# A graph network kernel: new instruction order on all engines, and the RMS scale spread by transposition

**Profile.** The page is one execution under the profiler, slowest core; times in us unless marked ns, Lnnn a source line. Parts: engine busy times, 40 slices in busy tenths (PEclk is TensorE's granted clock), DMA queues, the critical chain, the costliest instruction groups (busy, mean ns, idle before and its releaser), DMA issues.

```text
span 1294.5 us, 26946 instructions
## 1 busy us (share of the span) xinstructions
PE 1226.0 (95%) x8668; PEld 1129.9 (87%) x8668; DVE 1145.1 (88%) x3106; ACT 843.0 (65%) x1734; POOL 616.4 (48%) x686
## 2 busy tenths in 40 slices
PE   2999999999999999999999999999999999999665
PEld 2988999999999999999999999999999999998555
DVE  6588999999999999999999999999999999988763
ACT  1556667677676766777667676766767767676442
POOL 4344445544544455455445545544555454444421
PEclk9999999999999999999999999999999999999877
DMA  4010001111100011111001111100011100000000
GB/s 150 1 50 25 9 26 34 34 34 34 34 16 19 34 33 34 34 34 34 9 26 34 34 34 34 34 10 26 34 34 34 33 34 26 4 23 17 9 9 17
DMA packets 19289, 38.29 MB, mean 30 GB/s; under 512 B 2256, under 2 KB 2256, under 8 KB 19024
## 3 DMA queue, kind: packets, MB, share of 16 engines
q1 hardware_dynamic: 19152, 36.57, 8.4%
HBM read 28.18 MB, written 8.39 MB: 28 GB/s over the span
## 4 chain that ended last, share of the span: by engine, by line
PE 83%; DVE 9%; issue 5%; ACT 1%; DMA 1%; POOL 0%; DVEq 0%; SPq 0%; POOLq 0%; ACTq 0%
PE bank L372 23%; PE bank L384 18%; PE bank L385 17%; PE bank L386 17%; PE bank L378 4%; PE bank L592 2%; DVE perceptron L1161 2%; PE bank L667 1%; DVE hom L1137 1%; DVE h0n L973 1%; DVE silu L1172 1%; DMA rows<-in_rows_dram 1%; DVE hom L1132 1%; DVE norm_stats L961 1%; DVE mix L1154 1%
## 5 line engine op out<-in xcount | busy, mean ns | idle before, releaser
L1358 POOL TENSOR_TENSOR h_less_n<-h,candidate 128x512 f32<-128x512 f32 x32 | 41.1, 1286 | 329.6 <-ACT candidate L918 329.6
L384 PE MATMUL bank<-c_hi,weights_hi 128*128 128x256 f32 (+1 forms) x544 | 163.6, 301 | 0.0
L386 PE MATMUL bank<-c_hi,weights_lo 128*128 128x256 f32 (+1 forms) x544 | 156.5, 288 | 0.0
L385 PE MATMUL bank<-c_lo,weights_hi 128*128 128x256 f32 (+1 forms) x544 | 156.1, 287 | 0.0
L372 PEld LDWEIGHTS bank<-weights,silu 128*128 128x128 f32 x1024 | 127.5, 200 | 24.8 <-DVE silu L1172 22.2
L372 PE MATMUL bank<-weights,silu 128*128 128x128 f32 x1024 | 133.8, 287 | 9.1 <-DVE silu L1172 7.7
L1275 POOL TENSOR_TENSOR norm_scale<-norm_scale,minus_half 128x4 f32<-128x4 f32 x128 | 133.9, 1046 | 10.7
L1333 POOL TENSOR_TENSOR rms_scale<-mean_square,minus_half 128x4 f32<-128x4 f32 x32 | 33.3, 1041 | 216.7 <-DVE mean_square L1101 216.7
L384 PEld LDWEIGHTS bank<-c_hi,weights_hi 128*128 128x128 f32 x544 | 103.7, 191 | 0.4 <-issue 0.3
L385 PEld LDWEIGHTS bank<-c_lo,weights_hi 128*128 128x128 f32 x544 | 103.2, 190 | 0.1
L386 PEld LDWEIGHTS bank<-c_hi,weights_lo 128*128 128x128 f32 x544 | 103.1, 190 | 0.0
(11 more groups left out here) (225 smaller groups left out, 4344.0 us busy)
## 6 DMA issues: line engine op xcount, KB each, us to landing
x_in<-in_x_dram SPq DMA_DIRECT2D x32, 256.0 KB, 2.7
adj<-in_adj_dram SPq DMA_DIRECT2D x32, 256.0 KB, 3.0
adj_rows<-in_adj_rows_dram SPq DMA_DIRECT2D x32, 256.0 KB, 3.7
out_dram<-result SPq DMA_DIRECT2D x32, 256.0 KB, 2.0
perceptron<-in_split_dram SPq DMA_DIRECT2D x1, 1088.0 KB, 10.2
perceptron<-in_split_dram SPq DMA_DIRECT2D x1, 944.0 KB, 5.2
weights<-in_weights_dram SPq DMA_DIRECT2D x1, 640.0 KB, 6.3
rows<-in_rows_dram SPq DMA_DIRECT2D x1, 256.0 KB, 7.9
```

The costliest lines, as they stand in the source:

```text
L384: pe.matmul(out, a_hi, hi, start=start, stop=False, skip_group_check=True)
L385: pe.matmul(out, a_hi, lo, start=False, stop=False, skip_group_check=True)
L386: return pe.matmul(out, a_lo, hi, start=False, stop=stop, skip_group_check=True)
L1358: pool.tensor_tensor(h_less_n[:, :, :], h0[g % 2][:, :, :], candidate[:, :, :], ALU.subtract).then_inc(h_less_n_ready, 1)
```

**Old kernel.**

- median time (three runs): 1298.65 us
- profiled execution: 1296.33 us
- its span: 1294.5 us
- PE busy: 1226.0 us (95%)
- PEld (weight loads) busy: 1129.9 us (87%)
- DVE busy: 1145.1 us (88%)
- ACT busy: 843.0 us (65%)
- POOL busy: 616.4 us (48%)

**Computes.**

```python
def reference(x, adj, ...):
    h = relu(layernorm(x)); x = x + L0(h, adj)   # conv1, 17-tap conv2, exp(-dist) * adj messages, GRU
    h = relu(layernorm(x)); x = x + L1(h, adj)   # degree-normed hom, het, gate, elu
    h = relu(layernorm(x)); x = x + L2(h, adj)   # inner layer norm, adj @ h @ W_rel + h @ W_root
    h = relu(layernorm(x)); x = x + L3(h, adj)   # (eps*h + adj@h) @ W1 + b1, rmsnorm, silu, @ W2
    return x

def _rmsnorm(h, w, eps=1e-6):
    return h * rsqrt(mean(square(h), axis=-1, keepdims=True) + eps) * w
```

**Patch.** The loop keeps its 32 groups, but every engine gets a new order of the same pieces of work, with lags of -1 to 9 in place of 0 to 5: each engine counts its own lags, and TensorE now has groups of six successive lags (4 to 9) in one turn. Tiles move to other PSUM banks, and semaphores are renamed and merged. Besides the order:

- the scale column is spread by `transpose` of the column read with stride zero, in place of a matmul with the identity;
- `hom` is one fused operation for each graph (four) in place of a multiplication and a subtraction of the whole tile;
- the first 32 rows of `left` move from VectorE to ScalarE, and the sum for the degree from VectorE to GpSimd;
- `h0_lo` and `h1_lo` are made from PSUM with a fused relu;
- GpSimd splits the conv2 weights ahead of its loop, not inside the turn of the first group's stage A1 (which came after that group's first scale).

```diff
-LAG = {"N": 0, "A1": 1, "A2": 2, "B1": 3, "B2": 4, "C": 5}
-TURNS = GROUPS + LAG["C"]
+FIRST_TURN, LAST_LAG = -1, 10
...
+    def back(self, lag):
+        return Group(self.n - lag)
...
-    for t in range(TURNS):
-        turn(Turn(t))
+    for n in range(FIRST_TURN, GROUPS + LAST_LAG):
+        turn(Turn(n))
...
 @block.tensor
+            def spread(out, columns):
+                for b in range(PER):
+                    last = pe.transpose(out[:, b, :], columns[:, b:b + 1].to_broadcast([P, P]), identity[:, :])
+                return last
...
-                    per_graph(bank[0], lambda b: rms_scale[:, b:b + 1].to_broadcast([P, P]),
-                              lambda b: identity[:, :]).then_inc(rms_wide_done, 1)
...
+                g = t.back(9)
+                if g.real:
+                    pe.wait_ge(nmp_lo_ready, g.upto(-3))
+                    split_product(bank[3][:, :, :], "W1", 2 * P, agg_hi[:, :, :], agg_lo[:, :, :]).then_inc(hidden_done, 1)
...
+                g = t.back(8)
+                if g.real:
+                    split_product(bank[5][:, :, :], "W1", 0 * P, agg_hi[:, :, :], agg_lo[:, :, :]).then_inc(hidden_done, 1)
+                    pe.wait_ge(message_summed, g.upto(-4))
+                    split_product(bank[7][:, :, :], "W1", 3 * P, agg_hi[:, :, :], agg_lo[:, :, :]).then_inc(hidden_done, 1)
+                g = t.back(4)
+                if g.real:
+                    if g.past(2): pe.wait_ge(gate_summed, g.upto(2))
+                    split_product(bank[6][0:96, :, :], "se", 0, h0_hi[g % 2][:, :, :], h0_lo[g % 2][:, :, :], width=96).then_inc(se_done, 1)
+                g = t.back(6)
+                if g.real:
+                    pe.wait_ge(f_hom_0_ready, g.upto())
+                    per_graph(bank[1], lambda b: adj[g % 4][:, b, :], lambda b: f_hom[:, b, :]).then_inc(hom_done, 1)
+                g = t.back(8)
+                if g.real:
+                    pe.wait_ge(h2_col_ready, g.upto(-1))
+                    pe.wait_ge(rms_scale_ready, g.upto())
+                    spread(bank[4], rms_scale).then_inc(wide_done, 1)
+                g = t.back(7)
+                if g.real:
+                    pe.wait_ge(f_het_1_ready, g.upto(-1))
+                    pe.wait_ge(h2_col_lo_ready, g.upto())
+                    two_products(bank[2], h2_col_hi, h2_col_lo, rel_root_hi, rel_root_lo, 0).then_inc(rel_root_done, 1)
+                    if g.past(1): pe.wait_ge(hid_ready, g.steps(1, 4, 1))
+                    two_products(bank[5], h2_col_hi, h2_col_lo, rel_root_hi, rel_root_lo, 2).then_inc(rel_root_done, 1)
+                g = t.back(5)
+                if g.real:
+                    pe.wait_ge(message_summed, g.upto(-1))
+                    if g.past(3): pe.wait_ge(hid_ready, g.steps(2, 4, 3))
+                    split_product(bank[7][:, :, :], "hh", 0 * P, h0_hi[g % 2][:, :, :], h0_lo[g % 2][:, :, :], stop=False)
...
 @block.scalar
+                    act.activation(left[0:32, :, :], bank[6][0:32, :, :], ACT.Identity, bias=twice_se[0:32, :], scale=2.0)
...
 @block.vector
-                    dve.tensor_scalar(left[0:32, :, :], bank[7][0:32, :, :], column("se", 32), 2.0,
-                                      ALU.add, ALU.mult).then_inc(left_ready, 1)
...
-                    dve.tensor_tensor(hom[:, :, :], bank[1][:, :, :], scale, ALU.mult).then_inc(hom_ready, 1)
...
-                    dve.tensor_tensor(hom[:, :, :], hom[:, :, :], f_het[:, :, :], ALU.subtract).then_inc(difference_ready, 1)
...
+                    for b in range(PER):
+                        last = dve.scalar_tensor_tensor(out=hom[:, b, :], in0=bank[1][:, b, :], scalar=deg_scale[:, b:b + 1],
+                                                        in1=f_het[:, b, :], op0=ALU.mult, op1=ALU.subtract)
+                    last.then_inc(difference_ready, 1)
...
-                    dve.tensor_scalar(degree[:, :], row_sum[:, :], DEG_EPS, None, ALU.add).then_inc(degree_ready, 1)
...
 @block.gpsimd
+            split_conv2()
+
             def turn(t):
-                if t.A1.first: split_conv2()
...
+                    pool.tensor_scalar(deg_scale[:, :], row_sum[:, :], DEG_EPS, None, ALU.add).then_inc(degree_ready, 1)
...
```

More of the change, by code:

```diff
@@ L508, in turn @@
-                g = t.A2
+                    per_graph(bank[3], lambda b: h3[:, b, :], lambda b: adj_eps[:, b, :]).then_inc(agg_done, 1)
+                g = t.back(9)
                 if g.real:
-                    pair_conv_taps(range(2, 3))
+                    pe.wait_ge(silu_ready, g.steps(2, 4))
+                    per_graph(bank[1], lambda b: silu[2][:, b, :], lambda b: weight("W2", P, 2 * P), start=False, stop=False)
+                g = t.back(5)
+                if g.real:
+                    pe.wait_ge(odd_conv_ready, g.upto())
+                    per_graph(bank[4], lambda b: left[:, b, :], lambda b: right[:, b, :]).then_inc(dist_done, 1)
@@ new lines, in turn @@
+                g = t.back(9)
+                if g.real:
+                    pe.wait_ge(silu_ready, g.steps(3, 4))
+                    per_graph(bank[1], lambda b: silu[3][:, b, :], lambda b: weight("W2", P, 3 * P), start=False, stop=True)
+                g = t.back(4)
+                if g.real:
+                    pe.wait_ge(h0n_ready, g.upto())
+                    turned(bank[7], h0n).then_inc(h0_turned, 1)
+                g = t.back(5)
+                if g.real:
+                    pair_conv_taps(by_parity(bank[5]), range(3, 6))
+                    if g.first: pe.wait_ge(pool_setup, CONV2_READY)
+                    pair_conv_taps(by_parity(bank[5]), range(0, 3))
+                    even_conv_taps(by_parity(bank[5]), range(3, 6))
+                    pair_conv_taps(by_parity(bank[5]), range(6, 9)).then_inc(conv2_done, 1)
@@ L575, in turn @@
+                g = t.back(8)
+                if g.real:
+                    pe.wait_ge(square_ready, g.upto())
+                    for b in range(PER):
+                        last = pe.matmul(bank[0][:, 0, b:b + 1], square[:, b, :], ones[:, 0:1], start=True, stop=True,
+                                         skip_group_check=True)
+                    last.then_inc(square_summed, 1)
+                g = t.back(6)
                 if g.real:
                     pe.wait_ge(h1_ready, g.upto())
-                    pe.wait_ge(h1_lo_ready, g.upto())
@@ new lines, in turn @@
+                g = t.back(5)
+                if g.real:
+                    dve.scalar_tensor_tensor(out=elu_pos[:, :, :], in0=mix[:, :, :], scalar=0.0, in1=x1[:, :, :],
+                                             op0=ALU.max, op1=ALU.add)
+                g = t.back(6)
+                if g.real:
+                    dve.wait_ge(x3_ready, g.upto())
+                    for b in range(PER):
+                        last = dve.bn_stats(norm3.stats[:, b, :], x3[:, b, :])
+                    last.then_inc(norm3_moments_steps, 1)
@@ L1227, in turn @@
-                g = t.B1
+                    dve.scalar_tensor_tensor(out=x2[:, :, :], in0=elu_neg[:, :, :], scalar=-1.0, in1=elu_pos[:, :, :],
+                                             op0=ALU.add, op1=ALU.add).then_inc(x2_ready, 1)
+                g = t.back(1)
+                if g.real:
+                    dve.wait_ge(x_loaded[g % 4], g.transfers(4))
+                    if g.past(1): dve.wait_ge(norm0_moments_steps, g.steps(2, 2, 1))
+                    for b in range(PER):
+                        last = dve.bn_stats(norm0.stats[:, b, :], x_in[g % 4][:, b, :])
+                    last.then_inc(norm0_moments_steps, 1)
@@ L1228, in turn @@
+                g = t.back(7)
+                if g.real:
+                    dve.tensor_tensor(hidden[3][:, :, :], hidden[3][:, :, :], rms_wide[:, :, :], ALU.mult).then_inc(scaled_ready, 1)
+                g = t.back(5)
                 if g.real:
                     dve.wait_ge(x2_ready, g.upto())
[L1230 to L1231 removed]
+                    for b in range(PER):
+                        last = dve.bn_stats(norm2.stats[:, b, :], x2[:, b, :])
+                    last.then_inc(norm2_moments_steps, 1)
@@ L1232, in turn @@
+                g = t.back(6)
                 if g.real:
+                    dve.wait_ge(norm3_scale_steps, g.steps(2, 2))
+                    dve.scalar_tensor_tensor(out=norm3_bias[:, :], in0=norm3.moments[:, :, 0], scalar=-1.0, in1=norm3.scale[:, :],
+                                             op0=ALU.mult, op1=ALU.mult).then_inc(bias3_ready, 1)
+                g = t.back(5)
+                if g.real:
+                    dve.wait_ge(norm2_moments_steps, g.steps(1, 2))
+                    dve.sem_inc(dve_held, 1)
+                    for b in range(PER):
+                        last = dve.bn_aggr(norm2.moments[:, b, :], norm2.stats[:, b, :])
+                    last.then_inc(norm2_moments_steps, 1)
@@ new lines, in turn @@
+                if g.real:
+                    dve.wait_ge(norm0_scale_steps, g.steps(2, 2))
```

(74 more changed lines are left out.)

1145 lines of the change are left out of this document (456 added, 689 removed).

**Estimate beforehand.** The prediction took TensorE's matmul work to bound the steady part. From 1298.65 us it took 14.4 for the transposition and added 3 for the start and 4 for thin turns: 1291 us, range 1276 to 1325 us.

**Outcome.** The kernel now needs 4.3% less time.

| | before | after |
|---|---|---|
| median time | 1298.2 us (1296.71 to 1299.07, 4 runs) | 1241.64 us (1241.46 to 1242.19, 4 runs) |
| ratio | | 0.9566, 95% interval 0.955 to 0.9583 |
| span of the profiled execution | 1294.5 us | 1239.9 us |

What follows compares the result with a forecast made beforehand.

Steps and rivals of the forecast that it cites:

- 7 us of loss: Outside the steady turns: about 3 us lost at the start and 4 us for one more thin turn at each end.
- TensorE fills 299.67 of 300 us, so it sets the turn: Steady part: TensorE's matmuls, at the full granted clock, set the turn of 37.5 us; 32 groups take about 1200 us.
- The lighter VectorE is off the path and only adds slack: Steady part: fusing hom and moving left and degree off VectorE, busy 281.91 of 300 us, saves no time.
- The transposition saves 0.45 us a turn, 14.4 us, as long as the stride-zero operand costs nothing: Scale's spread on TensorE: 4.8 us in eight turns replaces the fp32 matmul's 8.4, saving 14.4 us over 32 turns.
- With no idle time on TensorE, a new order alone cannot shorten the turns: Steady part: reordering can only keep or lose the turns of 37.5 us; less matmul work can shorten them.
- The start costs 3 us and one more thin turn at each end costs 4 us: Start: weight split first adds 1.06 us and most of a normalisation, about 3 us; TensorE's extra lag adds 4 us.
- The way to the slower side: Steady turns: bank reuses make TensorE wait 1.2 us a turn, 38 us in all, about 1329 us; slower chance 0.28.

**Why the prediction was wrong about the size.**

The direction was right; the predicted 1291 us lies far above the measured 1241.64. The main cause of the gain is the new order together with the lighter VectorE, and not the saved matmul work alone: the changed kernel with the fp32 matmul put back for the spread still took 1257.87 us, against 1298.2 before. So 40 of the 56.6 us come without the transposition, and the prediction had put these parts at 7 us of loss. In the steady turns the new order leaves out pauses of TensorE's, half a us in every turn, in which it waited for VectorE; at the end it brings the last group through in 31 us less.

**"TensorE fills 299.67 of 300 us, so it sets the turn": this step failed.** It was half of the truth. The old turn (one pass of the loop) of 37.4 us was the length of a loop through two engines, VectorE from `agg_lo` (the low part of the last layer's aggregation) to `silu` (the input of the output product), and TensorE from the output product to the next `agg`. With only the transposition put into the old kernel, TensorE's busy time fell to 296.01 us of 300, a wait of 0.5 us a turn for `silu` came up, and the time was 1299.18 us against 1297.98: no gain. The mark was in the old trace: VectorE had 281.91 of 300 us, in each turn it waited 0.9 us for the input of `agg_lo`, where the loop closes, and TensorE's weight loads waited in each turn for `silu` (0.5 us) and ahead of the gram product, which needs `agg_lo` (0.4 us). The Trainium skill, page "Perfetto Trace Analysis", section "Identifying the Most-Contended Engine", warns that TensorE's matmul busy share is no good measure of how near it is to its limit, as pipelined matmuls look smaller in a trace, and goes by the share of the peak arithmetic and by the weight-load share in its place. The trace agrees that the busy share misleads: it was 299.67 of 300 with those waits in it, and weight loads were 276.96. What settled it was the kernel with that one part changed.

**"The lighter VectorE is off the path and only adds slack": this step failed.** With the old order kept, the transposition and a lighter VectorE (fused `hom`, part of `left` on ScalarE) took 1282.37 us against 1296.53, and the turn went from 37.43 to 36.96 us. The transposition alone had gained nothing, so the lighter VectorE is on the path. What it is worth alone was not run.

**"The transposition saves 0.45 us a turn, 14.4 us, as long as the stride-zero operand costs nothing": this held, in the new order.** The spread took 4.8 us in eight turns, as long as the ordinary transposition, and putting the fp32 matmul back cost 16.2 us. The Trainium skill, page "TensorE: Matmul & The Clock Gate", section "Terms", calls the fp32 transpose mode four times faster. Here four transpositions took 0.60 us where the eight matmul pieces of four products took 1.05, a factor of 1.75; piece by piece they start 0.11 us apart, four against eight, which makes 2. The measurement decides.

**"With no idle time on TensorE, a new order alone cannot shorten the turns": this step failed.** TensorE did have time to lose. With the old matmul in the new order the turn is 37.0 us, 0.43 less, with the same matmuls and 299.79 of 300 us busy. Read from the start of one matmul to the start of the next, the old order pauses twice in every turn, by 0.30 us ahead of the output product, waiting for `silu`, and by 0.21 ahead of the gram product, waiting for `agg_lo`. Both come from VectorE. A product of 512 columns lasts 0.39 us in the trace where the next usually starts after 0.23, so the busy time hid both. The new order has neither pause and one of 0.1 elsewhere. It is the order and not the lighter VectorE that removes them: in the old order with the transposition and the lighter VectorE both are still there, and the turn is 36.96 us in place of 36.54. That TensorE goes from fp32 to fp32r products less often in the new order (4.3 times a turn in place of 12.5) has no part in it: the new kernel with 4.6 more such changes a turn took 1259.25 us, but from start to start the pieces around a change took the same 0.80 us, and the longer turn (by 0.64 us) is a new wait for VectorE's `h1n` and two small pauses. The two gains in a turn, 0.46 from the transposition and 0.43 from the order, make 25 us in 28 turns, of the 27 us of the steady part.

**"The start costs 3 us and one more thin turn at each end costs 4 us": this step failed.** TensorE's stream began 1.1 us later (29.41 against 28.33), not 3: VectorE's first normalisation took 1.11 us in place of 8.50, but its statistics came at 25.16 us, behind a wait of 8.54 for `gram_hi`. The third group's gru transposition came 4 us earlier, though its result came 9.3 us later, so whether the start costs depends on the mark. From the 31st group's gru transposition to the end it is 23 us less (124.2 to 100.8), not more. That one more lag makes the end longer was the mistake. In the steady part a group does stay longer, 194.5 us from its first transposition on TensorE to its result in place of 187.8 (the 16th group). But the last group, in turns that are not full, takes 130.2 us in place of 161.2, and from its gru on each interval is shorter by 2 to 5 us. About 7 us of the end are the clock: in the old order TensorE sat idle for 38 of the last 95 us and was granted 0.76 to 0.83, in the new order 0.92 to 0.93, and the old kernel with useless matmuls in those gaps was granted 0.84 to 0.94 and took 1290.8 us, against 1297.98. The Trainium skill, page "TensorE: Matmul & The Clock Gate", Part 1, says that the throttled state is the default and activity releases it. The trace agrees: with the gaps filled, the clock rose and the end became shorter although TensorE did more. The other 16 us of the end were not isolated, and as the filled gaps brought the last 60 us to 0.84 only, more of the clock may be in them. The one place that was tried, the sum of squares moved ahead of two hidden products in the last three turns, gave 1295.85 us against 1296.96, no difference beyond the interval. The traces show many small pieces (waits for `h`, `agg_lo` and `gru` that are gone) and no single cause. The 4 us of the start are read from the traces alone too.

**The way to the slower side, TensorE waiting 1.2 us a turn,** did not come: its matmuls waited 0.2 us in 300. Fewer semaphore waits are no part of the gain either. The old kernel with 915 of 1388 satisfied waits of TensorE taken out took 1298.96 us, and the new one with 1024 put in 1242.18, against 1241.64.

The parts together, marked by the gru transpositions of the third and the 31st group: 4 us at the start, 27 in the 28 turns between them, 23 at the end, 54.6 us of span in all.

**What to carry to other kernels.**

A TensorE that is busy for 99.9% of the time doesn't show that it alone sets the turn, nor that it never waits. Look for a second engine that is nearly full (94% here) and whose one small wait each turn closes a loop, and test the two engines apart and together. Read TensorE from start to start, and look at the waits of its weight loads: a product that starts later than its kind usually does has waited, even where no idle time shows. Here two such places in a turn were worth as much as the transposition. A longer first product after a change of kind is no cost as long as it also starts earlier. For a pipeline's end follow the last group's chain through the pieces, rather than count the lags, and mind the clock that idle gaps cost.

**What the hardware showed that was not expected.**

- The first fp32r product of 256 columns after fp32 ones took 0.36 to 0.37 us, later ones 0.28 to 0.29, but it started earlier: four transpositions with a tap behind them took 0.80 us from start to start, as they did apart (0.44 and 0.36).
- A fp32r product of 512 columns lasts 0.39 us in the trace and the next starts 0.23 us behind it, so waits of 0.13 and 0.20 us left little or no idle time in its busy row; 0.5 us of pauses a turn stood in 299.67 us of 300.
- A transposition whose stationary operand is a column read with stride zero took 273 ns, as an ordinary one (272 to 273 ns), and 0.60 us for four where the fp32 matmul took 1.05.
- A satisfied semaphore wait of TensorE cost nothing that could be measured: 915 fewer or 1024 more moved the time by 1 us or less.
- At the lower level of the clock a 512-column fp32r product takes 0.63 us and the next starts 0.43 us later; at the upper 0.39 and 0.23. With useless matmuls in the gaps the granted clock went from 0.76 and 0.83 to 0.84 and 0.94, and the kernel became 7 us faster by doing more.
